# Cross-attention of 16 heads of 32: fp32 products of 32 rows in pairs of heads, in place of bf16 pieces over 128 rows

## The edit

Queries (`qf`) and keys (`kf`) stay in fp32, in four groups with a head on each 32 partitions. The pieces, their casts and subtractions on three engines and all DMAs of this stage are dropped. Work goes by pairs of heads: 8 pairs, 7 steps of up to two key tiles each. A score is one fp32 matmul over the head's 32 rows, the shift by the negated maximum one bf16 matmul over 2 rows for both tiles. The maximum products are fp32 matmuls over 32 rows too; those of the next pair, which lies on the other 64 rows, stand between this pair's scores. ScalarE takes the exponential bank by bank (512 columns) out of three banks. The division by the denominators and the output projection are done pair by pair, added into `xo` by VectorE, with a weight array that holds each head's 32 rows twice.

```diff
+KSTEPS = (KT + 1) // 2
+PAIRS = H // 2
+RINGS = 4
+ADDED = (1, 3, 5)
...
+    maxes = {(p, T): [] for p in range(-1, PAIRS) for T in range(KSTEPS)}
+    for p in range(PAIRS - 1):
+        for i, T in enumerate((0, 0, 1, 2, 3, 3, 4, 5)):
+            maxes[p, T].append(("max", p + 1, i))
...
+    plan = [("bank", "qproj", 0)] + [("bank", "kproj", 0, c) for c in range(4)]
+    for i in range(8):
+        plan.append(("pair", "max", 0, i))
+        if i < 6:
+            plan.append(("bank", "vproj", i))
+    plan += [("cut", 0), ("bank", "neg", 0)]
+    for p in range(PAIRS):
+        for T in range(KSTEPS):
+            plan.append(("scores", p, T, tuple(maxes[p, T])))
+            if p + 1 < PAIRS and T == 5:
+                plan.append(("cut", p + 1))
+            if T == 1 and p:
+                plan.append(("pair", "turn", p - 1))
+            if T:
+                plan.append(("weigh", p, T - 1))
+            plan += [("bank",) + e for e in extra[p, T]]
+        if p + 1 < PAIRS:
+            plan.append(("bank", "neg", p + 1))
+        plan += [("weigh", p, KSTEPS - 1), ("take", p)]
...
+            def max_product(of, i):
+                tok, lo = item(of[2])
+                r, n = rows(of[1], i), of[1] // 2
+                return pe.matmul(two(of)[:, i, 0:CH], qf[r, n, tok:tok + P], kf[r, n, lo:lo + CH], start=True, stop=True)
...
-                        for j in range(4):
-                            o = pair[0:m, j // 2, S * (j % 2):S * (j % 2) + S]
-                            pe.matmul(o, ka[:, n % WBUF, j, P * t:P * t + m], qa[:, j, n, :], start=True, stop=False)
-                            ins = pe.matmul(o, kb[0:66, n % WBUF, j, P * t:P * t + m], qb[0:66, j, n, :], start=False, stop=True)
...
+                    for at, t in enumerate(tiles):
+                        m = rows_in(t)
                         for i in range(2):
...
+                            pe.matmul(o[i][0:m, S * at:S * at + S], kf[rows(p, i), n, P * t:P * t + m], qf[rows(p, i), n, :],
+                                      start=(at == 0), stop=False)
+                        if at < len(items):
+                            of = items[at]
...
+                            wait_pair_reuse(pe, of)
+                            max_product(of, 0)
+                            max_product(of, 1).then_inc(pair_full, 1)
+                    m, wide = rows_in(tiles[0]), len(tiles)
+                    for i in range(2):
+                        r = slice(rows(p, i).start, rows(p, i).start + 2)
+                        shift = nq[r, p % 2, :].rearrange("p (a n) -> p a n", a=1).broadcast_to([2, wide, S])
+                        pe.matmul(o[i][0:m, 0:S * wide].rearrange("p (a n) -> p a n", a=wide), ones_b[r, 0:m], shift,
+                                  start=False, stop=True).then_inc(bank_full, 1)
...
+                    for i in range(2):
+                        of = ("scores", p, T, i)
+                        wait_bank_full(act, of)
+                        act.activation(pr[0:m, s % RINGS, i, 0:wide], bank(of)[0:m, 0:wide], ACT.Exp,
+                                       scale=scale).then_inc(bank_free, 1)
...
+                            ins = dve.scalar_tensor_tensor(
+                                out=xo[:, qt, :], in0=two(of)[:, i, P * qt:P * qt + P], scalar=rden[:, qt, i:i + 1],
+                                in1=xo[:, qt, :], op0=ALU.mult, op1=ALU.add)
```

More of the change, by code:

```diff
@@ L1565, in _, with tiles_of, rows_in @@
                     pool.tensor_tensor(out[:, :, :, :, 1], neg, out[:, :, :, :, 0], ALU.subtract).then_inc(cut, 1)
-WBUF = 3
-WLEAD = 7
+KSTEPS = (KT + 1) // 2
+PAIRS = H // 2
+RINGS = 4
+ADDED = (1, 3, 5)
+ADDS = len(ADDED)
 WCH = 4 * CH
-POOLED = [[t for t in range(KT - 1 if n + 1 < NG else KT // 2) if t % 3] for n in range(NG)]
-WLENGTH = dict(scores=1.0, weigh=0.9, qproj=1.0, kproj=1.0, vproj=1.0, neg=0.4)
+def tiles_of(T):
+    return range(2 * T, min(2 * T + 2, KT))
+def rows_in(t):
+    return min(P, LC - P * t)
@@ L1577, in wide_plan @@
 def wide_plan():
[L1582 to L1636, removed]
-    for step in plan:
[L1638 to L1648, removed]
@@ L1649, in wide_plan @@
-    return out, slot, ring
-def wide_cross(nc, k, scale, ct, xt, wq, wk, wv, w1, xo):
[L1657 to L1661, removed]
+    maxes = {(p, T): [] for p in range(-1, PAIRS) for T in range(KSTEPS)}
+    for p in range(PAIRS - 1):
+        for i, T in enumerate((0, 0, 1, 2, 3, 3, 4, 5)):
+            maxes[p, T].append(("max", p + 1, i))
+    extra = {key: [] for key in maxes}
+    for T in range(4):
+        extra[0, T] += [("vproj", t) for t in (2 * T + 6, 2 * T + 7) if t < KT]
@@ new lines, in wide_plan @@
+    extra[0, 3] += [("kproj", 1, 0)]
+    extra[0, 4] += [("kproj", 1, 1), ("kproj", 1, 2)]
+    extra[0, 5] += [("kproj", 1, 3)]
+    extra[1, 1] += [("qproj", 1)]
+    for n in (2, 3):
+        for c in range(4):
+            extra[2 * n - 2, c] += [("kproj", n, c)]
+    plan = [("bank", "qproj", 0)] + [("bank", "kproj", 0, c) for c in range(4)]
[4 more added lines that the diff above has]
+    plan += [("cut", 0), ("bank", "neg", 0)]
@@ new lines, in wide_plan @@
+    plan.append(("pair", "turn", PAIRS - 1))
+    banks, pairs = {}, {}
+    for step in plan:
+        if step[0] == "bank":
+            banks[step[1:]] = len(banks)
+        elif step[0] == "pair":
+            pairs[step[1:]] = len(pairs)
+        elif step[0] == "scores":
+            for i in range(2):
+                banks["scores", step[1], step[2], i] = len(banks)
+            for of in step[3]:
+                pairs[of] = len(pairs)
+    return plan, banks, pairs
+def wide_cross(nc, k, scale, ct, xt, wq, wk, wv, w1, xo):
+    plan, banks, pairs = wide_plan()
@@ L1664, in sb @@
             return k.sb(name, shape, dt, ctx)
[L1667 to L1690, removed]
-        obank, lbank = k.ps[:, 7, 0:S], k.ps[:, 7, S:2 * S]
-        def wait(eng, sem, count):
-            if count > 0:
-                eng.wait_ge(sem, count)
@@ L1697, in spair @@
[L1697 to L1745, removed]
+        qf, kf, v = sb("qf", [P, GT, S]), sb("kf", [P, GT, WCH]), sb("v", [P, KT, H * 32])
+        pr, acc = sb("probs", [P, RINGS, 2, 2 * S]), sb("probs_added", [P, 2, 2, 2 * S])
@@ new lines, in wide_cross, with bank, two, wait_bank_reuse @@
+        obank, lbank = k.ps[:, 7, 0:S], k.ps[:, 7, S:2 * S]
+        def bank(of):
+            return k.ps[:, banks[of] % 3, :]
+        def two(of):
+            return k.ps[:, 3 + 2 * (pairs[of] % 2):5 + 2 * (pairs[of] % 2), :]
+        def wait_bank_reuse(pe, of):
+            if banks[of] >= 3:
+                pe.wait_ge(bank_free, banks[of] - 2)
+        def wait_pair_reuse(pe, of):
+            if pairs[of] >= 2:
+                pe.wait_ge(pair_free, pairs[of] - 1)
+        def wait_bank_full(eng, of):
+            eng.wait_ge(bank_full, banks[of] + 1)
@@ L1747, in item, with wait_bank_free, rows, column @@
+        def wait_bank_free(eng, of):
+            eng.wait_ge(bank_free, banks[of] + 1)
+        def rows(p, i):
+            at = 32 * (2 * (p % 2) + i)
+            return slice(at, at + 32)
+        def column(p, T):
+            return p * KSTEPS + T
         def item(i):
-            return P * (i // 16), i // 4 % 4, min(CH * (i % 4), LC - CH)
+            return P * (i // 4), min(CH * (i % 4), LC - CH)
+        def adds_for(p, T):
+            return ADDS * p + sum(1 for a in ADDED if a <= max(T, 1))
@@ L1794, in _ @@
         @block.tensor
         def _(pe):
+            def max_product(of, i):
+                tok, lo = item(of[2])
+                r, n = rows(of[1], i), of[1] // 2
+                return pe.matmul(two(of)[:, i, 0:CH], qf[r, n, tok:tok + P], kf[r, n, lo:lo + CH], start=True, stop=True)
             for step in plan:
                 kind = step[0]
-                if kind == "fill":
-                    kind, of = step[1], step[1:]
-                    pair = spair(of)
-                    wait(pe, s_free, slot[of] - 1)
+                if kind == "bank":
+                    of = step[1:]
+                    kind = of[0]
+                    wait_bank_reuse(pe, of)
@@ L1803, in _ @@
                     if kind == "qproj":
-                        for a in range(GT):
-                            ins = pe.matmul(pair[:, a // 2, S * (a % 2):S * (a % 2) + S], wq[:, P * a:P * a + P], xt[:, 0:S],
-                                            start=True, stop=True)
+                        for i in range(2):
+                            a = 2 * of[1] + i
+                            ins = pe.matmul(bank(of)[:, S * i:S * i + S], wq[:, P * a:P * a + P], xt[:, 0:S], start=True,
+                                            stop=True)
@@ new lines, in _ @@
+                        n, lo = of[1], CH * of[2]
+                        ins = pe.matmul(bank(of)[:, 0:CH], wk[:, P * n:P * n + P], ct[:, lo:lo + CH], start=True, stop=True)
+                    elif kind == "vproj":
+                        t = of[1]
```

(197 more changed lines are left out.)

229 lines of the change are left out of this document (12 added, 217 removed).

## What the kernel has to compute

```python
H, D, C1, C2, S = 16, 32, 128, 64, 256
xn = _ln(x, lnx_g, lnx_b)                       # (256, 128)
yn = _ln(y, lny_g, lny_b)                       # (1601, 64)
q = einsum('bsc,hcd->bhsd', xn, wq)
k = einsum('btc,hcd->bhtd', yn, wk)
v = einsum('btc,hcd->bhtd', yn, wv)
a = softmax(einsum('bhsd,bhtd->bhst', q, k) * D ** (-0.5), axis=-1)
o = einsum('bhst,bhtd->bhsd', a, v).transpose(0, 2, 1, 3).reshape(B, S, H * D)
x_out = x + o @ li1_w + li1_b
```

## The kernel as it stood

| what | value |
|---|---|
| time, median of 3 (lowest to highest) | 762.06 us (761.43 to 764.63) |
| the profiled execution's own time, and its span | 764.6 us, 762.8 us |
| mean granted clock of the profiled core | 0.778 |
| PE / DVE / ACT / POOL busy in the span | 544.8 / 364.8 / 281.5 / 160.0 us |
| `wide_cross`: first query projection (L1805) to last addition (L1993) | 279.3 to 494.2 us |
| of that, up to the first score matmul | 279.3 to 342.1 us |

### One profiled run, no edit

One profiled execution on the slowest core, in us unless ns is written; L12 is line 12 of the kernel. 1 busy time (PEld: TensorE's weight loads), 2 busy tenths in 40 slices (PEclk: granted clock), 3 DMA queues, 4 the chain that ended last, 5 costly groups with the idle time before them and its releaser, 6 DMA issues. The chain is left out here.

```text
span 762.8 us, 9860 instructions; the slowest of 8 cores (752.3 to 762.8 us)
## 1 busy us (share of the span) xinstructions
PE 544.8 (71%) x3803; PEld 268.3 (35%) x3827; DVE 364.8 (48%) x628; ACT 281.5 (37%) x382; POOL 160.0 (21%) x187
## 2 busy tenths in 40 slices
PE   4692379998489763469897999764843238899865
PEld 2471232332156541014454555461522122233222
DVE  3542278771333545434746551143834118677334
ACT  3230015768222334013455356241231110566842
POOL 3310000000323364000345366024121120000002
PEclk9997559999775787556999899966675655799975
DMA  4365200000250009970909000004026520000000
GB/s 98 51 72 62 36 1 1 1 1 2 61 137 1 22 11 122 120 91 16 115 1 120 11 2 1 2 0 106 2 60 82 70 38 1 1 1 1 1 1 7
DMA packets 25781, 29.17 MB, mean 38 GB/s; under 512 B 8306, under 2 KB 18194, under 8 KB 25730
## 3 DMA queue, kind: packets, MB, share of 16 engines
q1 hardware_dynamic: 25542, 28.34, 25.9%
q0 software_dynamic: 192, 0.20, 0.1%
HBM read 9.59 MB, written 0.13 MB: 13 GB/s over the span
## 5 line engine op out<-in xcount | busy, mean ns | idle before, releaser
L1524 DVE TENSOR_REDUCE mx<-ps 128x2 f32<-128x802 f32 (+1 forms) x158 | 126.3, 830 | 68.4 <-PE ps L1435 66.3
L1492 ACT ACTIVATE probs<-ps 128x1024 f32<-128x1024 f32 (+1 forms) x104 | 105.0, 1025 | 36.7 <-PE ps L1424 35.3
L1978 DVE TENSOR_REDUCE mx<-ps 128x2 f32<-128x802 f32 (+1 forms) x81 | 64.5, 815 | 73.6 <-PE ps L1848 72.3
L1435 PE MATMUL ps<-kt,qs 128*128 128x401 bf16 x256 | 82.3, 401 | 10.4 <-DVE mx L1524 6.5
L1848 PE MATMUL ps<-ka,qa 128*128 128x401 bf16 x128 | 43.1, 409 | 39.1 <-DMA ka<-k 22.2
L1930 ACT ACTIVATE probs<-ps 128x1024 f32<-128x1024 f32 (+1 forms) x52 | 52.6, 1023 | 49.7 <-PE ps L1838 44.7
L1424 PE MATMUL ps<-qs,kt 128*128 128x512 bf16 (+1 forms) x184 | 59.4, 395 | 12.6 <-ACT qs L1484 9.1
L1451 PE MATMUL ps<-probs,v 128*9 128x256 f32 (+1 forms) x832 | 65.1, 385 | 0.7 <-ACT probs L1492 0.4
L2021 POOL TENSOR_TENSOR q_pieces<-q_pieces,probs 128x1024 f32<-128x1024 f32 x20 | 48.4, 2421 | 30.9 <-ACT probs L1930 29.9
L1837 PE MATMUL ps<-qa,ka 128*128 128x256 bf16 (+1 forms) x208 | 51.4, 282 | 1.4 <-ACT qb L1921 1.2
L1838 PE MATMUL ps<-qb,kb 66*128 66x256 bf16 (+1 forms) x208 | 51.3, 282 | 0.0
(11 more groups left out here) (384 smaller groups left out, 851.6 us busy)
## 6 DMA issues: line engine op xcount, KB each, us to landing
ka<-k SPq DMA_DIRECT2D x16, 400.2 KB, 12.5
kt<-k SPq DMA_DIRECT2D x24, 200.1 KB
kb<-k SPq DMA_DIRECT2D x8, 400.2 KB, 14.5
kt<-pad_rows SPq DMA_DIRECT2D x4, 400.2 KB
li<-in_L_xattn_a_li_w SPq DMA_DIRECT2D x6, 256.0 KB, 4.7
qa<-q_pieces SPq DMA_DIRECT2D x4, 256.0 KB, 6.7
ctx_s<-in_ctx_t SPq DMA_DIRECT2D x2, 400.2 KB, 4.9
qs<-q_pieces SPq DMA_DIRECT2D x18, 32.0 KB
```

The lines of the kernel that those rows point to most:

```text
L1435: ins = pe.matmul(bank(step, i)[:, 0:CH], qs[:, g, j, tok:tok + P], kt[:, g, lo:lo + CH], start=True, stop=True)
L1492: act.activation(pr[0:m, u % 3, :], pair[0:m].rearrange("p a n -> p (a n)"), ACT.Exp, scale=scale).then_inc(s_free, 1)
L1524: dve.tensor_reduce(mx[:, n % 2, i0:i0 + count], src, AX_X, ALU.max).then_inc(freed(step), 1)
L1978: dve.tensor_reduce(mx[:, n % 2, i0:i0 + count], src, AX_X, ALU.max).then_inc(freed(step), 1)
```

## Forecast, written ahead of the run

Until 342.1 us TensorE mostly waits (DMA, 32 maximum items), then TensorE itself limits. First score near 305 us plus 149 to 179 us ends the stage at 454 to 484, not 494 us: 737 us, range 720 to 760.

## Timing with the edit

Change in run time: +6.2%.

The changed kernel takes 809.26 us (805.77 to 812.51), the kernel before 761.74 us in the same comparison: a ratio of 1.0621, 95% interval 1.0575 to 1.0667. It is 47 us slower, where 25 us less were forecast. The profiled execution of the changed kernel took 805.77 us, with a span of 803.7 us on its slowest core (core 3); all eight cores are longer than before (784.3 to 803.7 us), at a mean granted clock of 0.743 to 0.767. In some executions the cores of one die show a lower granted clock and take longer: medians here are of all executions, ratios of the others alone.

A forecast was written before the change was run, and what follows sets the result against it.

The forecast's parts named there:

- 8 us for the lower clock: From first score to stage end: 8 us added for lower clock, beside 8 us of hand-overs and 15 us of projections.
- The start: Stage start: without pieces and DMAs, and with 8 maximum items not 32, first score near 305 us, 37 us saved.
- the 25 us of the sum: Before the first score: half query projection, four key chunks, eight items and six value tiles, at about 25 us.
- The overlap of the row groups: Within a pair: next pair's products beside the scores cut those two terms from 5.9 + 5.7 to about 7.9 us.
- The pair: One pair of heads: 14.8 us with overlap (118 us for eight), 18.5 us with two row groups at a time (148).
- The hand-overs: Between pairs of heads: 8 us in all, added to the eight pairs' sum with or without overlap.
- The other way round: Slower case: row groups don't overlap beyond two, fp32 work and exponentials wait; pair 22 us, kernel about 780 us; slower 0.09.

The follow-up runs named there:

- dense start: The changed kernel with its first query projection done six times over (12 fp32 products of 128 rows in place of 2): 805.51 us, ratio 1.0487.

## Review

### Why the prediction was wrong

The forecast was 737 us, with a range of 720 to 760 us; the kernel took 809.26 us, against 761.74 us before.

**Main cause.** Of the 47 us, 34 came from one wait between each two pairs of heads, and from the clock that it cost. GpSimd's order had a 2.34 us addition ahead of the cut (the split of the next pair's negated maxima into two bf16 pieces); TensorE stood idle 1.95 us for it, and at five of the six such waits on the slowest core the clock went from 1.00 to 0.50. With the three additions of a pair moved from steps 1, 3, 5 to steps 1, 2, 4, and nothing else, the kernel took 775.47 us (ratio 1.0181 to the kernel before, against 1.0621), and pairs 1 to 6 took 112.5 in place of 140.5 us. About 12 of these 28 us were the waits themselves, the rest was time at 1.2 GHz. The Trainium skill, "TensorE: Matmul & The Clock Gate", Part 1, says that the throttled state is the default and that activity releases it. The falls at the waits agree with it. That section of the Trainium skill ties the full clock to a busy engine, and that doesn't agree: TensorE was busy 77.41 of 80 us at 0.50, and the measurement decides.

**The step that failed: 8 us for the lower clock.** The prediction added 8 us for the lower clock in the stretch from the first score to the end. In the kernel before, that stretch ran at 0.92, and the lower clock took 12 of its 152 us. In the changed kernel it ran at 0.73, and the lower clock took about 60 of its 222 us (222 - 222 x 0.73, an estimate). The term was too small by some 50 us, out of 72 us between the forecast and the measured time. Three places lose the clock. The first is the waits between pairs, as above. The second is the last pair, which has no next pair's products beside its scores: with the additions moved it took 26.3 us at 0.57; with superfluous products on the other two row groups as well it took 17.4 us at 1.00, and the kernel 767.93 in place of 775.47 us. The third is the start: prologue (the projections and the first pair's maxima) and first pair ran at 0.50 for 80 us. Extra 128-row products ahead of them raised the clock for about 18 us, and it fell again at the wait for the first cut; with that wait filled, it fell in a run of maximum products on two row groups. All edits together (additions moved, dense start, superfluous products, and three value projections in the wait for the first cut) gave 762.44 us (ratio 0.9955), so the loss was removed, but no clear gain made. The median core of that kernel took 746 us, against 756 us before; in the profiled execution two cores, at 0.50 through the whole first pair, took 752.5 and 756.7 us and the other six 735.5 to 743.3 us. The slowest core sets the time.

**The start: the first score 37 us earlier forecast, 27 us measured.** Dropping the DMAs and the 24 items did what was said. The prologue took 35 us, not the 25 us of the sum, and ran at 0.50 throughout. With the extra 128-row products ahead of it, and at 1.00 for most of it, it took 28 us, those products included.

**The overlap of the row groups: right.** The forecast had the next pair's maximum products run beside this pair's scores, on the other two row groups. Four scores and two maximum products took 0.96 us at full clock, where two groups at a time would need 1.64 us, and four scores alone took 0.96 us too. The Trainium skill, "TensorE: Matmul & The Clock Gate", Part 3, states that small matmuls placed in different row groups run concurrently; the trace agrees. The overlap isn't what made the kernel slow.

**The pair: 14.8 us and 1 us of hand-over forecast, 17.7 us measured** at full clock without the boundary wait. The sum had no term for short waits within a pair: TensorE was idle 1.4 of 18 us, once per pair for 0.79 us on the exponential of the step before. Eight pairs of 17.7 us are 142 us and not 126. The rest of the difference is in the sizes of the work terms; no run takes them apart.

**The hand-overs: 1 us per pair forecast.** In the changed kernel the cut alone cost 1.95 us of idle TensorE per pair. The prediction gave no reason for its 1 us and didn't name GpSimd, in whose order the addition stood ahead of the cut. In the kernel before, the cut is made seven key tiles ahead of the scores that need it, and TensorE never stood waiting for it.

**The other way round: about 780 us** was given for two row groups at a time and fp32 work and exponentials waiting on one another, 22 us a pair. The direction, slower, had a chance of 0.09, and its mechanism wasn't the one that happened. That the pairs without a long fall took 21 to 24 us in the changed kernel, near its 22, is chance: the reasons were the wait and the clock.

Left open: why the clock doesn't come back during the first pair, with TensorE busy all the time, or comes back late and not at the same time on all cores, while the pairs after it mostly keep it; why equal waits of 1.95 us were followed by no time, by under 5 us or by over 20 us at the lower clock; and whether a prologue with all four row groups at work would keep the clock, which no run tried.

### What to carry to other kernels

Read the granted clock of every stretch of the stage before a sum is made, and give a changed stretch its own clock, above all where products get smaller: here the lower level cost an estimated 48 us more than before in the stretch from the first score on, beside 22 us of more work and waits. Follow the order of every engine in a chain that TensorE waits for; a side job of 2.34 us ahead of a 0.4 us link cost 34 us, by a wait of 1.95 us and the clock behind it. Where a stage has small products, try to keep some on all four row groups, even superfluous ones: here that made the last pair 9 us shorter and the kernel 7.5 us faster. Look at every core, not only at the slowest: the clock came back at different times on different cores, and one late core sets the time.

### What the runs showed of the hardware

- Four 32-row fp32 matmuls of 256 columns and two of 401 columns on four row groups took 0.96 us at 2.4 GHz.
- The clock fell at idle stretches of TensorE as short as 1.95 us and 2.25 us, and could stay at 0.50 for 23 to 42 us of nearly unbroken work behind them (22.56 of 23 us, 42.00 of 42 us). Of six waits of 1.95 us on one core, two were followed by such a stretch, three by one of under 5 us, and one by none.
- The last pair of heads took 26.3 us with products on two row groups and 17.4 us with more products, on four: 0.57 and 1.00 of the clock. One core of eight, in the kernel with moved additions and a dense start, kept 1.00 on two row groups and took 16.8 us.
- The clock also fell with hardly a wait (0.42 us) in a run of maximum products on two row groups, right after a stretch with projections between them that had kept 1.00 for 8 us.
